# Setup of the convolution tables: batches of 4, 8, 8 and 12 heads in place of 8, 16 and 8, and the work of the setup dealt out anew to the engines

**Profile.** How to read it: one execution, slowest core, us unless ns; L and a number is a source line. 1 busy time by engine, 2 the same in 40 slices (tenths; PEclk the granted TensorE clock), 3 DMA queues, 4 the chain that set the end, 5 groups by cost and what they waited for, 6 DMA issues and landing times.

```text
span 211.8 us, 4437 instructions
## 1 busy us (share of the span) xinstructions
PE 191.8 (91%) x1303; PEld 180.6 (85%) x1303; DVE 130.7 (62%) x363; ACT 98.8 (47%) x278; POOL 105.0 (50%) x118
## 2 busy tenths in 40 slices
PE   0688709979999999999999999999999999999992
PEld 0465609979999999999999999999999999999991
DVE  4999996866465555546556655556555555555653
ACT  2552233544454555555555555555555555555331
POOL 3789958804444444444444444444444444544000
PEclk9999955999999999999999999999999999999999
DMA  3900804306737565565565565565666665566332
GB/s 99 336 34 10 239 4 149 102 0 199 197 111 243 164 212 183 196 206 185 202 194 197 203 197 194 193 199 199 200 192 195 193 204 196 194 198 211 99 110 99
DMA packets 20788, 35.67 MB, mean 168 GB/s; under 512 B 3574, under 2 KB 3990, under 8 KB 20652
## 3 DMA queue, kind: packets, MB, share of 16 engines
q1 hardware_dynamic: 20780, 35.58, 52.6%
HBM read 27.10 MB, written 8.47 MB: 168 GB/s over the span
## 4 chain that ended last, share of the span: by engine, by line
PE 77%; DVE 17%; issue 1%; ACT 1%; DMA 1%; DVEq 0%
PE ffn_ps L841 44%; PE conv_ps L827 26%; PE ffn_ps L856 4%; DVE ang_c L581 3%; PE zt_ps L851 2%; DVE sin_f L670 1%; DVE amp_f L672 1%; DVE amp_c L666 1%; DMA modes<-modes_in 1%; DVE o_sb L729 1%; DVE ang_c L584 1%; DVE ang_f L602 1%; DVE c L758 1%; DVE ang_c L590 1%; ACT c_hi L472 1%
## 5 line engine op out<-in xcount | busy, mean ns | idle before, releaser
L331 POOL TENSOR_TENSOR u_lo<-u_raw,u_hi 128x512 fp32r<-128x512 f32 x32 | 41.4, 1295 | 80.2 <-ACT u_hi L398 80.2
L841 PE MATMUL ffn_ps<-w_hi,c_hi 128*128 128x292 f32 (+1 forms) x256 | 78.7, 307 | 0.2 <-DVE o_sb L729 0.2
L841 PE MATMUL ffn_ps<-w_hi,c_lo 128*128 128x292 f32 (+1 forms) x256 | 74.2, 290 | 0.0
L841 PE MATMUL ffn_ps<-w_lo,c_hi 128*128 128x292 f32 (+1 forms) x256 | 73.9, 289 | 0.0
L841 PEld LDWEIGHTS ffn_ps<-w_hi,c_hi 128*128 128x128 f32 x256 | 48.6, 190 | 0.5 <-issue 0.3
L841 PEld LDWEIGHTS ffn_ps<-w_lo,c_hi 128*128 128x128 f32 x256 | 48.7, 190 | 0.0
L841 PEld LDWEIGHTS ffn_ps<-w_hi,c_lo 128*128 128x128 f32 x256 | 48.5, 189 | 0.0
L335 POOL TENSOR_TENSOR t_lo<-t_raw,t_hi 128x512 fp32r<-128x512 f32 x31 | 40.4, 1303 | 4.2 <-DVE t_lo L717 2.0
L760 DVE TENSOR_TENSOR c_lo<-c,c_hi 128x512 fp32r<-128x512 f32 x32 | 22.2, 692 | 27.6 <-ACT c_hi L472 27.6
L827 PE MATMUL conv_ps<-u_hi,t_lo 128*128 128x512 f32 (+3 forms) x128 | 27.1, 335 | 5.9 <-DVE t_lo L717 5.9
L402 ACT ACTIVATE t_hi<-t_raw 128x512 fp32r<-128x512 f32 x32 | 20.2, 630 | 19.5 <-DMA t_raw<-kpad 19.5
(11 more groups left out here) (144 smaller groups left out, 205.7 us busy)
## 6 DMA issues: line engine op xcount, KB each, us to landing
u_raw<-u_in SPq DMA_DIRECT2D x32, 256.0 KB, 3.1
t_raw<-kpad SPq DMA_DIRECT2D x32, 256.0 KB, 3.7
x_sb<-x_in SPq DMA_DIRECT2D x32, 256.0 KB, 3.1
out<-o_sb SPq DMA_DIRECT2D x32, 256.0 KB, 2.0
w_raw<-wt_in SPq DMA_DIRECT2D x1, 1024.0 KB, 7.3
la<-la_in SPq DMA_DIRECT2D x1, 256.0 KB
lb<-lb_in SPq DMA_DIRECT2D x1, 256.0 KB
const<-const_in SPq DMA_DIRECT2D x1, 160.5 KB, 2.4
```

The lines of the kernel that those rows point to most:

```text
L331: P_.tensor_tensor(u_lo[:, p], u_raw[:, p], u_hi[:, p].bitcast(f32), ALU.subtract).then_inc(u_lo_ready, 1)
L841: mm = nc.tensor.matmul(ffn_ps[:, p, bank, 0:cols.stop - cols.start], cc[:, p, j * P:(j + 1) * P], w[:, j, cols], start=(n == 0 and j == 0 ...
```

**Starting point.**

| what | before |
|---|---|
| time, median of 3 | 216.98 us (216.01 to 217.26) |
| profiled execution, its span | 211.8 us |
| TensorE busy | 191.8 us, 91% |
| VectorE busy | 130.7 us, 62% |
| GpSimd busy | 105.0 us, 50% |
| ScalarE busy | 98.8 us, 47% |
| one element-wise pass over 128x512 on VectorE (L760) | 692 ns |
| one such pass on GpSimd (L331) | 1295 ns |

**Computes.**

```python
def _get_kernel(log_dt, C, log_A_real, A_imag, length):
    Cc = C[..., 0] + 1j * C[..., 1]
    dt = jnp.exp(log_dt)
    A = -jnp.exp(log_A_real) + 1j * A_imag
    dtA = A * dt[:, None]
    P = dtA[:, :, None] * jnp.arange(length, dtype=jnp.float32)
    Cs = Cc * (jnp.exp(dtA) - 1.0) / A
    K = 2.0 * jnp.einsum('hn,hnl->hl', Cs, jnp.exp(P)).real      # H 32, N 64, L 512
    return K
# cond, on u = x: (128, 32, 512)
u_m = u * mask[:, None, :]                       # arange(512) < length of the sequence
y = irfft(rfft(u_m, n=2 * L) * rfft(kernel, n=2 * L), n=2 * L)[..., :L]
y = (y + u_m * D[:, None]) * mask[:, None, :]
# ffn, on y
base = einsum('bth,oh->bto', y, W_base) + b_base
z = einsum('bth,erh->bter', y, lora_A[active])                   # 4 experts of rank 8
contribs = einsum('bter,eor->bteo', z, lora_B[active]) * 2.0
logits = (einsum('bth,eh->bte', y, router_W) + router_b)[..., active]
alpha = softmax(log(domain_prior[active] + 1e-12) + logits)
out = x + base + einsum('bteo,bte->bto', contribs, alpha)
```

**Modification.** The batches are of 4, 8, 8 and 12 heads. Of batch 0 GpSimd makes the coarse angles, and the factors of the coefficient that don't need the sines; VectorE makes the fine angles between the steps of its exponential, and finishes both tables. Both decay tables double in one instruction. The lag-0 term D is added as the filter leaves PSUM, on VectorE alone, in place of products on TensorE; batch 0 has one store, and head 0's blocks are loaded in two pieces, of which the first alone releases the first products. The weights are split on VectorE in four pieces in place of one instruction of 2048 columns on GpSimd, and the masks are made on VectorE. VectorE makes the angles of batches 1 and 2 ahead of the weights' split and of head 0's low part, and those of batch 3 behind them, ahead of step 0. The sines of batch 1 stand ahead of ScalarE's step 0, those of batches 2 and 3 at the end of it. The tables of batch 1 are finished in step 1, multiplied and stored in step 2, and head 4's blocks wait for that store; those of batches 2 and 3 come in steps 5 to 9. Ten steps are written out ahead of the loop, in place of six. The loads of the small inputs are in another order.

```diff
-BATCHES = ((0, 8), (8, 24), (24, H))
+BATCHES = ((0, 4), (4, 12), (12, 20), (20, H))
...
-WARM_UP = 9
+WARM_UP = 8
...
-        LOOP = (3, 15)
+        LOOP = (5, 15)
...
+            def store_k(n):
+                first, last = BATCHES[n]
+                sp.wait_ge(k_ready, n + 1)
+                for g in range(first // GH, last // GH):
+                    rows = kpad[g * GH:(g + 1) * GH, P:].rearrange("h (a b) -> h a b", b=FINE)
+                    sp.dma_start(rows, k_sb[:, g, :]).then_inc(k_stored[n], 16)
+            row = kpad[0:1, :]
+            store_k(0)
             sp.wait_ge(zeros_stored, 16)
-            for p in range(2):
-                sp.wait_ge(first_k_stored[p], 16)
-                load_t(p, p)
-            store_k(0, (2, 3))
+            sp.wait_ge(k_stored[0], 16)
+            sp.dma_start(t_raw[:, 0, 0:P], bass.AP(row.tensor, row.offset + 1, [[1, P], [1, P]])).then_inc(
+                first_block_loaded, 16)
...
+                if not inner and s in (2, 7, 9):
+                    store_k(max(1, (s - 3) // 2))
...
+                    elif s + 2 in (4, 12):
+                        sp.wait_ge(k_stored[(s + 2) // 4 // 2 + 1], 32)
...
+            pool.wait_ge(turn16_ready, 1)
+            P_.tensor_tensor(ang_c[:, hs], turn[:, 1, hs].rearrange("p (h o) -> p h o", o=1).broadcast_to([P, heads, COARSE]),
+                             coarse.rearrange("p (o n) -> p o n", o=1).broadcast_to([P, heads, COARSE]),
+                             ALU.mult).then_inc(pool_step, 1)
+            pool.wait_ge(pool_step, done + 1)
+            P_.tensor_scalar(ang_c[:, hs], ang_c[:, hs], const[:, C_OFF:C_OFF + 1], 1.0, ALU.add, ALU.mult).then_inc(pool_step, 1)
+            pool.wait_ge(pool_step, done + 2)
+            P_.tensor_scalar(sin_c[:, hs], ang_c[:, hs], MAGIC, 1.0, ALU.add, ALU.mult).then_inc(pool_step, 1)
+            pool.wait_ge(pool_step, done + 3)
+            P_.tensor_scalar(sin_c[:, hs], sin_c[:, hs], -MAGIC, 1.0, ALU.add, ALU.mult).then_inc(pool_step, 1)
+            pool.wait_ge(inv_a2_ready, 1)
+            P_.tensor_tensor(gain[:, :, :], gain[:, :, :],
+                             inv_a2[:, :].rearrange("p (a h) -> p a h", a=1).broadcast_to([P, 3, H]),
+                             ALU.mult).then_inc(gain_ready, 1)
+            pool.wait_ge(pool_step, done + 4)
+            P_.tensor_tensor(ang_c[:, hs], ang_c[:, hs], sin_c[:, hs], ALU.subtract).then_inc(ang_ready, 1)
             done += 4
-            pool.wait_ge(pool_step, done)
...
+            def decays(first, last, done):
+                for n in range(5):
+                    w = 1 << n
+                    sides = slice(0, 2) if n < 4 else slice(1, 2)
+                    count = sides.stop - sides.start
+                    base = decay[:, sides, hs] if n == 0 else pw[:, sides, n, hs]
+                    pool.wait_ge(pool_step, done)
+                    if n < 4 and first == 0:
+                        whole = decay[:, :, :] if n == 0 else pw[:, :, n]
+                        P_.tensor_tensor(pw[:, :, n + 1], whole, whole, ALU.mult).then_inc(pool_step, 1)
+                        done += 1
+                    P_.tensor_tensor(
+                        amp[:, sides, hs, w:2 * w], amp[:, sides, hs, 0:w],
+                        base.rearrange("p a (h o) -> p a h o", o=1).broadcast_to([P, count, last - first, w]),
+                        ALU.mult).then_inc(amp_c_ready if n == 4 else pool_step, 1)
+                    done += n < 4
+                return done
...
+            done = decays(*BATCHES[0], done)
...
+            pool.wait_ge(u_lo_ready, 1)
...
-            pool.wait_ge(w_hi_ready, 2)
-            P_.tensor_tensor(w_lo[:, :, 0:L], w_raw[:, :, :], w_hi[:, :, 0:L].bitcast(f32), ALU.subtract).then_inc(w_ready, 1)
-            decays(*BATCHES[1])
+            done = decays(*BATCHES[1], done)
             pool.wait_ge(t_lo_ready, 1)
             split_t(1, 1)
-            decays(*BATCHES[2])
...
+            split(2, 0, False)
+            split(3, 1, False)
+            split(4, 0, False)
+            done = decays(*BATCHES[2], done)
+            split(5, 1, False)
+            done = decays(*BATCHES[3], done)
+            steps(pool, split, 6, H)
...
             sines(0)
+            for p in range(2):
+                split_u(p, p, 16)
+            act.wait_ge(w_loaded, 16)
+            for j in range(J):
+                A.activation(w_hi[:, j, 0:L], w_raw[:, j], ACT.Copy).then_inc(w_hi_ready, 1)
             act.wait_ge(picked, 2)
             A.activation(lora_b[0:3 * E * R, :], pick_ps[0:3 * E * R, :], ACT.Copy, scale=SCALING).then_inc(lora_b_hi, 1)
+            act.wait_ge(first_block_loaded, 16)
+            A.activation(t_hi[:, 0, 0:P], t_raw[:, 0, 0:P], ACT.Copy).then_inc(first_block_hi, 1)
+            act.wait_ge(t_loaded[0], 16)
+            A.activation(t_hi[:, 0, P:], t_raw[:, 0, P:], ACT.Copy).then_inc(t_hi_ready, 1)
+            split_t(1, 1, 16)
             A.activation(lora_b[LORA_K - 2:LORA_K, :], b_raw[LORA_K - 2:LORA_K, :], ACT.Copy).then_inc(lora_b_hi, 1)
             act.wait_ge(picked, 3)
             A.activation(w_hi[:, :, L:], pick_a_ps, ACT.Copy).then_inc(w_hi_ready, 1)
-            act.wait_ge(w_loaded, 16)
-            A.activation(w_hi[:, :, 0:L], w_raw[:, :, :], ACT.Copy).then_inc(w_hi_ready, 1)
-            k_out(0, (2, 3))
-            for p in range(2):
-                split_t(p, p, 16)
             sines(1)
-            sines(2)
             def step(s, p, inner):
                 q = 1 - p
@@ -472,8 +502,9 @@
                     nc.scalar.activation(c_hi[:, p], c[:, p], ACT.Copy).then_inc(c_hi_ready, 1)
...
+                if not inner and s == 0:
+                    sines(2)
+                    sines(3)
...
+            dve.wait_ge(square_ready, 1)
+            V.reciprocal(inv_a2[:, :], tmp[1][:, :]).then_inc(inv_a2_ready, 1)
...
+            t_p = did(V.tensor_tensor(prod[:, 1], gain[:, 1:3], pair(tmp[5]), ALU.mult))
...
             def sides(n):
                 hs = slice(*BATCHES[n])
                 c = coef[:, :, hs].rearrange("p a (h o) -> p a h o", o=1).broadcast_to([P, 2, hs.stop - hs.start, FINE])
-                if n:
-                    dve.wait_ge(sin_ready, 2 * n + 1)
-                    dve.wait_ge(amp_c_ready, n + 1)
-                    V.tensor_tensor(amp_c[:, hs], amp_c[:, hs], sin_c[:, hs], ALU.mult).then_inc(table_ready, 1)
-                dve.wait_ge(sin_ready, 2 * n + 2)
-                dve.wait_ge(amp_f_ready, n + 1)
+                dve.wait_ge(sin_ready, 2 * n + 1)
                 after(t_p)
                 link(V.tensor_tensor(sin_f[:, :, hs], sin_f[:, :, hs], c, ALU.mult))
                 link(V.tensor_tensor(sin_f[:, 0, hs], sin_f[:, 0, hs], sin_f[:, 1, hs], ALU.add))
+                dve.wait_ge(amp_c_ready, n + 1)
                 V.tensor_tensor(amp_f[:, hs], amp_f[:, hs], sin_f[:, 0, hs], ALU.mult).then_inc(table_ready, 1)
-            def k_out(n, channels):
+                dve.wait_ge(sin_ready, 2 * n + 2)
+                V.tensor_tensor(amp_c[:, hs], amp_c[:, hs], sin_c[:, hs], ALU.mult).then_inc(table_ready, 1)
+            def angles(n):
+                hs = slice(*BATCHES[n])
+                dve.wait_ge(turn16_ready, 1)
+                t_f = did(fine_turns(hs))
+                t_c = did(coarse_turns(hs))
+                after(t_f)
+                t_f = did(fine_offset(hs))
+                after(t_c)
+                t_c = did(coarse_offset(hs))
+                after(t_f)
+                t_f = did(fine_whole(hs))
+                after(t_c)
+                t_c = did(coarse_whole(hs))
+                after(t_f)
+                fine_rest(hs).then_inc(ang_ready, 1)
+                after(t_c)
+                coarse_rest(hs).then_inc(ang_ready, 1)
+            def k_out(n):
                 first, last = (h // GH for h in BATCHES[n])
                 dve.wait_ge(k_done, n + 1)
-                for h in channels:
+                for h in range(GH):
                     rows = slice(h * COARSE, (h + 1) * COARSE)
-                    own = k_ps[n][rows].rearrange("p (m x b) -> p m x b", x=2 * P // FINE, b=FINE)[:, :, h::3 * GH, :]
-                    to = k_sb[rows, first:last, :].rearrange("p (m r) b -> p m r b", r=2)
-                    V.tensor_copy(to, own).then_inc(k_ready_dve, 1)
+                    k = V.tensor_tensor(k_sb[rows, first:last, :], k_ps[rows, first:last, h], d_lag0[rows, first:last, :], ALU.add)
+                k.then_inc(k_ready, 1)
             sides(0)
+            dve.wait_ge(u_hi_ready, 1)
+            V.tensor_tensor(u_lo[:, 0], u_raw[:, 0], u_hi[:, 0].bitcast(f32), ALU.subtract).then_inc(u_lo_ready, 1)
+            dve.wait_ge(d_loaded, 16)
+            dve.wait_ge(k_done, 1)
+            V.tensor_tensor(k_sb[:, 0], first_k_ps, d_lag0[:, 0], ALU.add).then_inc(k_ready, 1)
             dve.wait_ge(prior_ready, 1)
```

(158 more changed lines are left out.)

267 lines of the change are left out of this document (81 added, 186 removed).

**Forecast.** TensorE was taken to bound the kernel after head 4, so the time was its convolution's start plus a fixed tail. Gains 1.3 + 1.2 + 1.5 less 1.8 made 2.2 us faster: 214.8 us, range 211.8 to 217.6.

**After the run.** The edit cost 8.5% of the run time.

The changed kernel took 235.41 us (median of 4 runs, 234.63 to 240.42) against 216.8 us (4 runs) before: 1.0848 times as long, 95% interval 1.0796 to 1.09. The profiled span went from 211.8 to 233.1 us. Executions of one kernel differ by a few us: the profiled one of the kernel before is shorter than all 13 that were measured later (spans of 212.4 to 215.2 us), so the differences between the two profiles, up to 21.3 us, are larger than that of the medians, 18.6 us, and the ratio leaves out the one of 240.42 us.

The account below looks back on a forecast made before the run.

Parts of the forecast that it names:

- The time is the start of head 4's convolution: Whole kernel: TensorE, 90% busy or more after head 4, sets the time; convolution start at 54.12 us plus a nearly unchanged tail.
- VectorE is free of the first tables: Setup: shorter first tables free VectorE some 2 us earlier, near 16.2 us instead of 18.16 plus copies.
- The list ahead of head 0's masking: VectorE before head 0: angles, weights' split, low part, masks and LoRA pieces sum to 15.4 us; masking 1.3 us earlier.
- The first transpose's wait: Behind head 0's FFN: the smaller second batch frees VectorE sooner, so the 1.18 us wait before the first transpose should go.
- table products between heads 0 and 4: VectorE between heads 0 and 4: the smaller second batch removes about 1.5 us of table products.
- The clock: TensorE still idles before head 0's FFN, so the clock of 0.5 stays with that FFN; 0.3 us is given back.
- Head 4 needs batch 1: Head 4: the second batch's store, load and split end about when its convolution is due, costing 0.5 to 1 us.
- Later tables in steps 5 to 9: Steps 5 to 9: making the later tables there gives back 0.7 us.
- The way to a slower kernel: Second batch's round trip holds head 4 for 3 to 4 us and the clock falls again: 218.5 us; slower had chance 0.19.

**Why the prediction was wrong.**

The forecast was 214.8 us (211.8 to 217.6), 2.2 us faster; measured were 235.41 us, 18.6 us slower.

**The main cause.** SyncE issues the stores of the finished filters and the loads of the coming heads from one list. In steps 2, 7 and 9 the change puts the store, and the wait for the copy that VectorE makes at the end of that step, ahead of the loads of the head two steps on. So those loads go out about a step late. Heads 9 and 11 need nothing of the batch that is stored there. Head 4 does: the first batch has four heads in place of eight, so its filter comes with batch 1, and it waits for the whole way through memory. ScalarE splits that head's `u` and `t` ahead of its next exponential, stands for the loads, and TensorE, which wants the exponential's result for a transpose, stands 5.92, 5.41 and 5.56 us, with its granted clock at 0.53 to 0.73 on average in the stretches around the three waits. The clock fell from 1.00 to 0.50, from 2.4 to 1.2 GHz, while TensorE stood, and was still 0.50 behind the waits: from 52.3 to 55.4, from 89.0 to 92.5 and from 107.8 to 112.0 us. With the stores of steps 7 and 9 put behind the loads and nothing else altered, the kernel took 224.81 us; with batch 1 also finished, multiplied and stored one step sooner, 215.45 us, the same as the kernel before within the interval (0.9971, 0.9927 to 1.0014). The kernel before with nothing but its stores put ahead of its loads took 226.55 us, 10.9 us more than its 215.69 us. The two moves account for 10.6 and 9.4 us, together 20.0 us, which is all of the loss: 18.6 us against the kernel before as first measured (216.8 us), 19.7 us against the 215.69 us measured beside these runs.

The Trainium skill, page "PSUM — Partial Sum Buffer", section "Engine vs sequencer instructions", states that the queues of ScalarE, VectorE and GpSimd are strictly first in, first out. The trace agrees: head 1's exponential ran at 50.88 us though its maximum was ready at 44.61, behind a split that waited for a load. The Trainium skill, page "DMA: Bandwidth & Descriptors", section "Anatomy of one DMA — SWDGE (gpsimd) path", says that DMA engines do not wait on semaphores, the wait is made on the issuing sequencer before dispatch. For SyncE, the issuer here, the trace agrees: while it waited for the copy of batch 1, no transfer of its list was issued between 26.33 and 43.66 us, head 4's `u` included, which needs no filter.

Step by step:

- *The time is the start of head 4's convolution, 54.12 us, plus a tail that the change hardly touches.* This frame failed. Head 4's convolution started at 55.80 us, only 1.7 us later, and the rest of the profiled execution took 177.3 us in place of 157.7, 19.6 us more: the second and third wait and the later tables lie in the part that the sum took as fixed.
- *VectorE is free of the first tables near 16.2 us instead of 18.16.* Right, and better: the first filter left PSUM at 15.07 us.
- *The list ahead of head 0's masking is 15.4 us, so the masking starts at 31.6 us instead of 32.91, a gain of 1.3.* The mechanism was right, the size was off: the masking started at 29.70 us, a gain of 3.2. The list took 14.1 us from 15.58 us on. The 28 heads of angles took about 5.4 us (15.58 to 21.0) and 2.8 us (26.98 to 29.78), 8.2 in place of 9.6; the weights' split took 2.48 us in place of 2.7 and the masks 0.86 in place of 0.8.
- *The first transpose's wait of 1.18 us goes.* Half right: it was 0.55 us. Head 2's masking was still 4.5 us ahead of the kernel before.
- *About 1.5 us of table products between heads 0 and 4 go.* Right in kind, too small: VectorE spent 4.4 us on them (34.83 to 39.27) in place of 7.0 (34.90 to 38.30 and 40.21 to 43.81).
- *The clock costs 0.3 us.* Too small: it counted no fall behind a wait in the middle of the kernel. The products of head 2's linear layer behind the first wait started 0.21 us apart, and 0.12 us apart in the step before: an estimate from these figures is 1.1 us for its twelve products alone.
- *Head 4 needs batch 1, whose store, load and split end about when its convolution is due, for 0.5 to 1 us.* This term failed too, and first in time. The round trip was foreseen; the date was not. Head 4's blocks are due not at its own convolution in step 4 but in step 3, because ScalarE's list has their split ahead of the exponential of head 1. The store went out at 43.66 us, landed in 1.92 us, the load took 4.08 us, and TensorE stood 5.92 us.
- *Later tables in steps 5 to 9 cost 0.7 us.* This term failed most. It gave the tables 0.7 us and left out SyncE's list. Heads 9 and 11 were loaded behind stores that they don't need, for 5.41 and 5.56 us of waiting; by the maskings, the two intervals of 10.9 and 12.3 us are 5.5 and 6.9 us longer than the usual 5.4, 12.4 us in all. The tables themselves cost more too: 3.4 us between heads 5 and 7.
- *The way to a slower kernel: batch 1's round trip holds head 4 for 3 to 4 us, 218.5 us.* The right mechanism for the first of three waits, 5.92 us in place of 3 to 4; the other two come from loads that stand behind a store they don't need.
- Another explanation was that the angles ahead of head 0 or the sines ahead of the first exponential cost the time. It fell: with the last batch's angles moved behind head 0 the kernel took 235.24 us, and with angles and sines left in place, but both moves made, it took 215.45 us.

Where the shorter setup went is in part open. In the kernel with both moves head 4's masking was 6.2 us ahead of the kernel before (49.99 against 56.18 us), head 7's 1.1 us (72.12 against 73.20), head 10's level (89.43 against 89.40) and head 11's 2.7 us behind (97.77 against 95.05). Its profiled execution took 217.13 us, more than its median, so only the places are read from it. The last of them is the main cause again: batch 3's store, issued at 86.99 us, still stands ahead of the loads of head 12, whose `u` went out at 90.72, and TensorE stood 2.79 us for the transpose. The largest part is in steps 5 and 6, where the tables of batches 2 and 3 are finished on VectorE. The same stretch of the changed kernel, with VectorE, GpSimd and TensorE in its timeline:

```profile
66.66 1.44 POOL L376 TENSOR_TENSOR u_lo<-u_raw,u_hi 128x512 fp32r<-128x512 f32 x1 [2.92 <-ACT u_hi L437]
66.98 1.26 DVE L670 TENSOR_TENSOR amp<-amp,sin_f 128x128 f32<-128x128 f32 x1
68.06 1.31 POOL L380 TENSOR_TENSOR t_lo<-t_raw,t_hi 128x512 fp32r<-128x512 f32 x1
68.17 1.48 DVE L672 TENSOR_TENSOR amp<-amp,sin_c 128x256 f32<-128x256 f32 x1
...
70.39 0.37 PE L865 MATMUL ffn_ps<-w_hi,c_hi 128*128 128x292 f32 x1 [2.11 <-DVE o_sb L743]
```

The two products took 1.26 and 1.48 us. In the kernel with both moves, where batch 1's tables are finished in step 0 and GpSimd does nothing, the same two shapes took 0.29 and 0.42 us:

```profile
32.63 0.29 DVE L670 TENSOR_TENSOR amp<-amp,sin_f 128x128 f32<-128x128 f32 x1
32.84 0.42 DVE L672 TENSOR_TENSOR amp<-amp,sin_c 128x256 f32<-128x256 f32 x1
```

In the changed kernel each ends near the end of one of GpSimd's instructions, the residual behind them comes late, and TensorE waits 2.11 us. That this and batch 3's store eat the rest of the lead was read from the traces; no run took them away.

**What to carry to other kernels.**

A list that issues both stores and loads should have a store whose data come late behind the loads of the coming step; a store ahead of them makes the loads as late as its data. A store behind its step's loads can still hold up those of the next step: with the stores of steps 7 and 9 behind their loads, heads 10 and 11 stood 8.2 us apart in place of some 5.4. Where a load needs the store itself, as head 4's did, only finishing the data sooner helps; that gave 9.4 us here. The due date of a load is that of the first instruction on any engine that stands behind it in program order, not that of the product that uses it: here a split on ScalarE made it a full step sooner. When batches are moved, write down for each the step in which it is finished, stored, loaded and first waited for, and compare these with the kernel before, ahead of any sum of busy times.

**What the runs showed of the hardware.**

VectorE's products with both inputs in SBUF lasted about to the end of a GpSimd pass that had begun ahead of them: 0.29 us became 1.26 us for 128x128 and 0.42 us became 1.48 us for 128x256, beside passes of 1.44 and 1.31 us. The Trainium skill, page "SBUF — State Buffer", section "Who interferes with whom", says that a VectorE instruction with two SBUF inputs contends with a GpSimd instruction that reads SBUF; these rows agree. A VectorE addition of the same kernel with one input in PSUM (128x512, at 55.26 us) took its usual 0.69 us beside a GpSimd pass of 1.28 us that had begun at 54.66. In the kernel before, the 4.93 us angle product beside GpSimd's 5.00 us split fits the same reading, and the same product at half the width took 0.51 us beside GpSimd's short decay products.
